# Two attentions and a routed layer on one core: sums moved to the end of DVE's group, one score product over all keys, memory operands of 128 rows, and ACT's copies ahead of its exponentials

## The chip, the cores and the metric

One core of a Trainium2 chip runs the whole kernel. The metric is device time in microseconds (us), the median of three runs. PE is the matrix engine, PEld its weight loads, DVE the vector engine, ACT the scalar engine, POOL the GpSimd engine, SP the queue that starts most transfers. PSUM is where PE writes: 8 banks of 128 rows by 512 floats, called `bank[:, n, :]` here.

## The reference

One decoder layer on x of 2 rows by 512 tokens by 128 features, in float32.

```python
# 1: causal self attention, 16 heads of 8, with a clipped relative bias
logits = where(causal, (q @ k.T + bias) * scale, -inf)     # bias[i, j] = q[i] . rel_key[clip(j - i + 255, 0, 255)]
x = layernorm(x + softmax(logits) @ v @ Wo + bo)
# 2: cross attention, 16 heads of 64, keys and values from x itself and from 32 memories per row
k = concat([xn @ Wk, memories @ Wm]); v = concat([xn @ Wv, memories @ Wm])
x = layernorm(x + softmax(q @ k.T * scale) @ v @ Wo + bo)
# 3: each token goes to one of 8 experts, with a capacity of 128
x = layernorm(x + gate * (expert(x) + b))
```

## The kernel before

Every engine runs its own list of instructions in the order in which the Python code issues them; semaphores tie the lists together (`wait_ge`). No planner moves anything, so the order on an engine is the order of the loops for that engine.

**The first attention** works in 32 groups (`gg`, 16 per row of x, `g = gg % 16`) of 32 queries. A group has four tiles of 8 queries by 16 heads, 128 rows each. A tile's scores go to bank 0 to 3, over the 32(g + 1) keys that causality leaves. Where the tile's first query is past 256, `scores_a` makes them in three products: far keys (L618), near keys (L619), and the relative bias over the near keys added to the second (L620); up to there, in two (L619, L620). A float32 product appears as two matmul records with a weight load each; a transpose as one. DVE takes the maximum (`max_a`, L942), ACT the exponential (`exp_a`, L441), PE transposes the probabilities in one to four chunks of 128 keys (`transposes_a`, L559) into banks 4 and 5 by turns, and a chunk is copied out by DVE where its running number is even (L1078), by ACT where it is odd (L411 into `probT_a`). A chunk's transposes wait for the copy of the chunk two before it.

`pv_a(gg)` multiplies by the values (L658), behind a small product (L650) that spreads the reciprocals of the sums over the heads. DVE makes those reciprocals in `recip_a(gg)` (L948, L950: the pair below), and `take_out(gg)` (L1029, L1032, L1034: the three sums below) takes the result from bank 6. PE's `pv_a(gg)` waits for `recip_a(gg)` and for `take_out(gg - 1)`.

The engines are staggered. In iteration `gg` PE does the scores of group gg + 1, tile 0; `pv_a(gg - 1)`; then for t = 0 to 3 the scores of group gg + 1, tile t + 1, and the transposes of group gg, chunk t. DVE does in the same iteration `max_a(gg + 1, 0)`, then for each t `max_a(gg + 1, t + 1)` and, if it is DVE's, the copy of chunk t; `recip_a(gg)` and `take_out(gg - 1)` stand at t = 0, behind the second maximum. ACT has `exp_a(gg + 1, t + 1)` and then its copy of chunk t. POOL builds the operands of a later group. In groups 16 to 28 other work of the first row of x (projection out, norms, first pieces of the second attention) stands at the head of iterations.

**The second attention** has 64 units (8 pairs of heads by 4 tiles of 128 queries, for 2 rows of x). A unit on PE: eight transposes of 128 by 128 and one of 64 columns by 128 (the memories' probabilities, L805 through the helper at L559), the scores of the unit after next (L726, operands of 64 rows), a piece of the next pair's projections (L686 to L688, L703 and L704, or L709; L787 in the last pair), the product of the memories (L844, `vm_pair` and `probTm` of 64 rows), and the product with the values (L847, results of 64 rows). DVE copies one head's transposes and the memories' (L1095), ACT the other head's.

**The rest** (from about 549 us on) is the routed layer.

Of the kernel before, what the change touches and what calls it, by code (L numbers as in the profile page):

```python
# [27 lines left out]
P = 128  # L28
NB, S, E = 2, 512, 128
# [8 lines left out]
GT = GI // QI  # L38
# [58 lines left out]
def decoder_layer(nc, x, ctx, wq, bq, wk, bk, wv, bv, wo, bo, rel, ln_g, ln_b, xwq, xwkv, xwm, xwo, xbo,  # L97
                  wg, we, be, out):
    with ExitStack() as stack:
# [78 lines left out]
        v_pair = [sb(f"v_pair{k}", [P, T, P]) for k in range(2)]  # L178
        vm_pair = [sb(f"vm_pair{k}", [2 * M, P]) for k in range(2)]
        prob_b = [sb(f"prob_b{i}", [P, 2, KEYS]) for i in range(2)]  # L180
        stat_b = sb("stat_b", [P, 2, 3, 2])
        probT_b = [sb(f"probT_b{h}", [P, T, P]) for h in range(2)]
        probTm = sb("probTm", [2 * M, P])
        outT_b = sb("outT_b", [P, NP, S])
# [224 lines left out]
        def _(act):  # L409
# [67 lines left out]
            for gg in range(NB * G):  # L477
# [19 lines left out]
                for t in range(GT):  # L497
                    if gg + 1 < NB * G and t < GT - 1:
                        exp_a(gg + 1, t + 1)
                    if gg == NB * G - 1 and t < 2:  # L500
                        exp_b(0, t)
                    n = gg // G * NTR + TR0[gg % G] + t
                    if t < chunks(gg % G) and n % 2 == 1:
                        rows_n = min(P, GI * (gg % G + 1) - P * t)
                        act.wait_ge(pe_tra, n + 1)
                        copy(probT_a[0:rows_n, t, :], bank[0:rows_n, 5, :], a_eva)


# [48 lines left out]
        def _(pe):  # L557
# [45 lines left out]
            def scores_a(gg, t):  # L603
                b, g = gg // G, gg % G
                if t == 0:
                    pe.wait_ge(g_build, 2 * (gg + 1))
                if g == 0 and t == 0:
                    pe.wait_ge(v_prep, b * 3 + 2)
                if gg == 0 and t == 0:
                    pe.wait_ge(ld_toep, 16 * QI)  # L610
                if gg > 0:
                    pe.wait_ge(a_expa, GT * (gg - 1) + t + 1)
                n = GI * (g + 1)
                q0 = GI * g + QI * t
                tile = slice(QI * t, QI * (t + 1))
                near = max(0, q0 - REL)
                if near:
                    pe.matmul(bank[:, t, 0:near], q_heads[gg % 2][:, tile, :], kT[b][:, 0:near], start=True, stop=True)  # L618
                pe.matmul(bank[:, t, near:n], q_heads[gg % 2][:, tile, :], kT[b][:, near:n], start=True, stop=False)  # L619
                pe.matmul(bank[:, t, near:n], q_pos[gg % 2][:, tile, :], toep[:, WIN - q0 + near:WIN - q0 + n],  # L620
                          start=False, stop=True).then_inc(pe_sa, 1)

# [167 lines left out]
            def unit(u):  # L790
# [6 lines left out]
                for h in range(2):  # L797
# [4 lines left out]
                    if h == 1:  # L802
                        if u > 0:
                            pe.wait_ge(a_ob, u)
                        last = transpose_to(bank[0:2 * M, 6, P:2 * P],  # L805
                                            prob_b[u % 2][:].rearrange("p h n -> p (h n)")[:, S:S + 2 * M])
                    last.then_inc(pe_trb, 1)
# [103 lines left out]
        def _(dve):  # L911
# [133 lines left out]
            for gg in range(NB * G):  # L1045
# [21 lines left out]
                for t in range(GT):  # L1067
                    if gg + 1 < NB * G and t < GT - 1:
                        max_a(gg + 1, t + 1)
                    if t == 0:  # L1070
                        recip_a(gg)
                    if t == 0 and gg > 0:
                        take_out(gg - 1)
                    n = b * NTR + TR0[g] + t
# [4 lines left out]
                    if gg == NB * G - 1 and t < 2:  # L1079
                        max_b(0, t)  # L1080
            recip_b(0)
            take_out(NB * G - 1)
# [4 lines left out]
            def unit(u):  # L1087
# [6 lines left out]
                dve.wait_ge(pe_trb, u * 2 + 2)  # L1094
                dve.tensor_copy(probTm[:], bank[0:2 * M, 6, P:2 * P]).then_inc(v_evm, 1)  # L1095
                if it < 2 and pg + 1 < NB * NP:
# [143 lines left out]
```

## Time and profile before

| | us |
|---|---|
| median of 3 runs (lowest, highest) | 591.08 (590.34, 594.02) |
| the profiled execution, its own time | 589.01 |
| its span | 586.6 |
| PE busy, DVE, ACT, POOL | 536.4, 345.0, 280.7, 205.8 |

A span is counted from the first to the last instruction that the profile shows; the execution's own time is 2.4 us longer. The timeline views give each instruction's start and length; instructions of a kind that follow each other are one line with a count. A matmul's length includes its way through the array, so the distance between two starts, and not the length, is what PE spends on a record.

### The profile page before, as it was taken

How to read it: one execution, taken by the hardware profiler on the slowest of the kernel's cores; microseconds unless marked ns; L12 is line 12 of the kernel's file. 1: busy time of each engine (PE TensorE's matmuls, PEld its weight loads, DVE VectorE, ACT ScalarE, POOL GpSimd, SP SyncE). 2: the span in 40 equal slices, each digit the busy share in tenths (PEclk: the TensorE clock that was granted, in tenths of full speed). 3: DMA queues.
4: the chain of work that ended last, by engine and by line, in shares of the span. 5: the costliest groups of instructions: out<-in, count | busy, mean ns of one | idle time of the engine just before them, and what ended most of it. 6: DMA issues, size and time to landing. Idle time of an engine off the chain costs nothing.

```text
span 586.6 us, 11919 instructions
## 1 busy us (share of the span) xinstructions
PE 536.4 (91%) x4727; PEld 427.4 (73%) x4727; DVE 345.0 (59%) x975; ACT 280.7 (48%) x777; POOL 205.8 (35%) x256
## 2 busy tenths in 40 slices
PE   4589999999999999789999999999999999999882
PEld 2567888778787877567777777777777777778540
DVE  2134655457865645686666676564666765663267
ACT  2233354444454444445565556652655565554142
POOL 4415433335543230242433343332333333432034
PEclk9567999999999999899999999999999999999897
DMA  3755550000000000000000000000000000000001
GB/s 96 95 74 113 73 64 2 1 1 2 1 0 2 1 20 1 1 20 1 19 20 20 15 7 19 19 19 1 20 20 14 6 19 20 1 1 2 0 0 36
DMA packets 19416, 12.41 MB, mean 21 GB/s; under 512 B 2585, under 2 KB 18146, under 8 KB 19362
## 3 DMA queue, kind: packets, MB, share of 16 engines
q1 hardware_dynamic: 18962, 11.52, 10.9%
q8 instruction: 37, 0.61, 0.4%
q10 hardware_dynamic: 400, 0.15, 0.1%
q14 instruction: 17, 0.14, 0.1%
HBM read 10.47 MB, written 1.05 MB: 20 GB/s over the span
## 4 chain that ended last, share of the span: by engine, by line
PE 70%; DVE 17%; DMA 5%; ACT 3%; issue 2%; SPq 1%; POOL 1%; POOLq 0%; DVEq 0%; ACTq 0%
PE bank L559 14%; PE bank L847 10%; PE bank L619 7%; PE bank L620 6%; PE bank L726 6%; DMA q_rep<-q_scratch 4%; PE bank L844 4%; PE bank L658 4%; DVE probT_b L1091 4%; PE bank L709 3%; PE bank L618 2%; PE bank L686 2%; DVE stat_a L942 2%; PE bank L869 2%; DVE k_low L998 2%
## 5 line engine op out<-in xcount | busy, mean ns | idle before, releaser
L353 POOL TENSOR_SCALAR prob_b<-prob_b,stat_b 128x544 f32<-128x544 f32 x128 | 90.5, 720 | 192.4 <-DVE stat_b L1023 192.3
L458 ACT ACTIVATE prob_b<-bank,stat_b 128x544 f32<-128x544 f32 x128 | 90.3, 710 | 78.4 <-DVE stat_b L1017 78.4
L441 ACT ACTIVATE prob_a<-bank,stat_a 128x32 f32<-128x32 f32 (+15 forms) x128 | 62.2, 487 | 127.2 <-DVE stat_a L942 127.0
L942 DVE TENSOR_REDUCE stat_a<-bank 128x1 f32<-128x32 f32 (+15 forms) x128 | 55.3, 438 | 92.1 <-PE bank L620 91.6
L1017 DVE TENSOR_REDUCE stat_b<-bank 128x1 f32<-128x544 f32 x128 | 86.8, 720 | 15.6 <-PE bank L726 15.4
L1091 DVE COPY probT_b<-bank 128x512 f32<-128x512 f32 x64 | 44.3, 692 | 83.5 <-PE bank L559 83.5
L619 PE MATMUL bank<-kT,q_heads 128*128 128x288 f32 (+11 forms) x256 | 76.8, 385 | 14.3 <-POOL q_pos L337 13.6
L559 PE MATMUL bank<-ident,prob_b 128*128 128x128 f32 (+1 forms) x576 | 77.4, 279 | 0.5 <-ACT outT_b L411 0.5
L620 PE MATMUL bank<-toep,q_pos 128*128 128x288 f32 (+11 forms) x256 | 73.9, 373 | 0.0
L324 POOL TENSOR_TENSOR q_heads<-qT,head_mask 128x512 f32<-128x512 f32 x32 | 33.7, 1054 | 108.2 <-PE bank L620 106.0
L847 PE MATMUL bank<-probT_b,v_pair 128*64 128x128 f32 x1024 | 70.0, 279 | 0.0
L559 PEld LDWEIGHTS bank<-ident,prob_b 128*128 128x128 f32 (+1 forms) x576 | 60.0, 137 | 12.1 <-issue 10.8
L847 PEld LDWEIGHTS bank<-probT_b,v_pair 128*64 128x64 f32 x1024 | 54.6, 136 | 7.7
L411 ACT ACTIVATE probT_b<-bank 128x512 f32<-128x512 f32 x64 | 38.3, 599 | 45.4 <-PE bank L559 45.4
L619 PEld LDWEIGHTS bank<-kT,q_heads 128*128 128x128 f32 x256 | 45.1, 212 | 19.9 <-issue 13.2
L559 PE MATMUL bank<-ident,prob_a 128*128 128x128 f32 (+3 forms) x320 | 50.3, 282 | 4.9 <-ACT probT_a L411 4.6
L620 PEld LDWEIGHTS bank<-toep,q_pos 128*128 128x128 f32 x256 | 50.3, 212 | 5.8
L559 PEld LDWEIGHTS bank<-ident,prob_a 128*128 128x128 f32 (+3 forms) x320 | 38.7, 137 | 14.7 <-ACT probT_a L411 6.5
L337 POOL TENSOR_TENSOR q_pos<-q_rep,head_mask 64x512 f32<-64x512 f32 x32 | 42.5, 1327 | 18.6 <-DMA q_rep<-q_scratch 17.3
L726 PE MATMUL bank<-k_high,q_high 64*128 64x272 f32 x256 | 43.8, 339 | 1.2 <-ACT prob_b L458 1.2
L726 PE MATMUL bank<-k_low,q_high 64*128 64x272 f32 x256 | 37.0, 286 | 0.0
L726 PE MATMUL bank<-k_high,q_low 64*128 64x272 f32 x256 | 36.9, 286 | 0.0
(161 smaller groups left out, 810.5 us busy)
## 6 DMA issues: line engine op xcount, KB each, us to landing
q_rep<-q_scratch SPq DMA_DIRECT2D x8, 256.0 KB
w_pair<-in_L_xattn_Wkv SPq DMA_DIRECT2D x32, 64.0 KB, 2.1
q_rep<-q_scratch SPq DMA_DIRECT2D x8, 192.0 KB
w_pair<-in_L_xattn_Wq SPq DMA_DIRECT2D x16, 64.0 KB, 2.0
w_pair<-in_L_xattn_Wm SPq DMA_DIRECT2D x16, 64.0 KB, 2.1
x_sb<-in_x SPq DMA_DIRECT2D x2, 256.0 KB, 3.3
q_rep<-q_scratch SPq DMA_DIRECT2D x8, 64.0 KB
xwo_sb<-in_L_xattn_Wo SPq DMA_DIRECT2D x1, 512.0 KB
```

What stands on the lines that cost most here:

```text
L337: pool.tensor_tensor(q_pos[k][0:n].rearrange("p (t i) h -> p t i h", i=QI), rep, pick, ALU.mult).then_inc(g_build, 1)
L353: pool.tensor_scalar(row, row, stat_b[:, u % 2, 2, h:h + 1], 1.0, ALU.mult, ALU.mult).then_inc(g_nb, 1)
L441: act.activation(prob_a[gg % 2][:, t, 0:n], bank[:, t, 0:n], ACT.Exp, bias=stat_a[:, 0, gg % 2, t:t + 1], scale=1.0, accum_out=stat_a[:, 1 ...
L458: act.activation(prob_b[u % 2][:, h, :].rearrange("p (c n) -> p c n", c=2), bank[:, 2 * h:2 * h + 2, 0:KH], ACT.Exp, bias=stat_b[:, u % 2, ...
L559: return pe.transpose(out, in_, ident[0:k, 0:k])
L619: pe.matmul(bank[:, t, near:n], q_heads[gg % 2][:, tile, :], kT[b][:, near:n], start=True, stop=False)
L620: pe.matmul(bank[:, t, near:n], q_pos[gg % 2][:, tile, :], toep[:, WIN - q0 + near:WIN - q0 + n], start=False, stop=True).then_inc(pe_sa, 1)
L726: last = pe.matmul(bank[:, 2 * h + c, 0:KH], q[k][OWN[h], tile], key[k][OWN[h], keys], start=(n == 0), stop=(n == 2))
L847: last = pe.matmul(bank[OWN[h], 6, 0:P], v_pair[k][:, c, OWN[h]], probT_b[h][:, c, :], start=False, stop=(c == T - 1), tile_position=(0, X ...
L942: dve.tensor_reduce(stat_a[:, 0, gg % 2, t:t + 1], bank[:, t, 0:GI * (gg % G + 1)], AX.X, ALU.max, negate=True).then_inc(v_maxa, 1)
L1017: dve.tensor_reduce(stat_b[:, u % 2, 0, h:h + 1], bank[:, 2 * h:2 * h + 2, 0:KH], AX.XY, ALU.max, negate=True).then_inc(v_maxb, 1)
L1091: dve.tensor_copy(probT_b[0][:], bank[:, 4, :].rearrange("p (c n) -> p c n", n=P)).then_inc(v_evb, 1)
```

## The change

Four edits. (1) On DVE, `recip_a` and `take_out` move from t = 0 to behind all maxima and copies of the iteration. (2) `scores_a` makes one product over all keys where there were two, and the bias is added to the near ones as before. (3) The transpose of the memories' probabilities takes 128 columns (the 64 behind the memories' are other keys' probabilities), its copy and the memory product have 128 rows, and the rows 64 to 127 of `vm_pair` stay zero. (4) On ACT, in each t, the copy of a chunk stands ahead of the exponential of tile t + 1.

```diff
--- before.py
+++ after.py
@@ -176,11 +176,11 @@
         k_high = [sb(f"k_high{k}", [P, KEYS + M], F32R) for k in range(2)]
         k_low = [sb(f"k_low{k}", [P, KEYS + M], F32R) for k in range(2)]
         v_pair = [sb(f"v_pair{k}", [P, T, P]) for k in range(2)]
-        vm_pair = [sb(f"vm_pair{k}", [2 * M, P]) for k in range(2)]
+        vm_pair = [sb(f"vm_pair{k}", [P, P]) for k in range(2)]
         prob_b = [sb(f"prob_b{i}", [P, 2, KEYS]) for i in range(2)]
         stat_b = sb("stat_b", [P, 2, 3, 2])
         probT_b = [sb(f"probT_b{h}", [P, T, P]) for h in range(2)]
-        probTm = sb("probTm", [2 * M, P])
+        probTm = sb("probTm", [P, P])
         outT_b = sb("outT_b", [P, NP, S])
 
         x2T = sb("x2T", [P, TT * P])
@@ -495,15 +495,15 @@
                 if gg + 1 < NB * G:
                     exp_a(gg + 1, 0)
                 for t in range(GT):
-                    if gg + 1 < NB * G and t < GT - 1:
-                        exp_a(gg + 1, t + 1)
-                    if gg == NB * G - 1 and t < 2:
-                        exp_b(0, t)
                     n = gg // G * NTR + TR0[gg % G] + t
                     if t < chunks(gg % G) and n % 2 == 1:
                         rows_n = min(P, GI * (gg % G + 1) - P * t)
                         act.wait_ge(pe_tra, n + 1)
                         copy(probT_a[0:rows_n, t, :], bank[0:rows_n, 5, :], a_eva)
+                    if gg + 1 < NB * G and t < GT - 1:
+                        exp_a(gg + 1, t + 1)
+                    if gg == NB * G - 1 and t < 2:
+                        exp_b(0, t)
 
 
             def unit(u):
@@ -614,11 +614,10 @@
                 q0 = GI * g + QI * t
                 tile = slice(QI * t, QI * (t + 1))
                 near = max(0, q0 - REL)
-                if near:
-                    pe.matmul(bank[:, t, 0:near], q_heads[gg % 2][:, tile, :], kT[b][:, 0:near], start=True, stop=True)
-                pe.matmul(bank[:, t, near:n], q_heads[gg % 2][:, tile, :], kT[b][:, near:n], start=True, stop=False)
+                pe.matmul(bank[:, t, 0:n], q_heads[gg % 2][:, tile, :], kT[b][:, 0:n], start=True, stop=False,
+                          skip_group_check=True)
                 pe.matmul(bank[:, t, near:n], q_pos[gg % 2][:, tile, :], toep[:, WIN - q0 + near:WIN - q0 + n],
-                          start=False, stop=True).then_inc(pe_sa, 1)
+                          start=False, stop=True, skip_group_check=True).then_inc(pe_sa, 1)
 
             def evacuated(n):
 
@@ -802,8 +801,8 @@
                     if h == 1:
                         if u > 0:
                             pe.wait_ge(a_ob, u)
-                        last = transpose_to(bank[0:2 * M, 6, P:2 * P],
-                                            prob_b[u % 2][:].rearrange("p h n -> p (h n)")[:, S:S + 2 * M])
+                        last = transpose_to(bank[:, 6, P:2 * P],
+                                            prob_b[u % 2][:].rearrange("p h n -> p (h n)")[:, S:S + P])
                     last.then_inc(pe_trb, 1)
 
                 if u + 2 < NB * NU:
@@ -1067,10 +1066,6 @@
                 for t in range(GT):
                     if gg + 1 < NB * G and t < GT - 1:
                         max_a(gg + 1, t + 1)
-                    if t == 0:
-                        recip_a(gg)
-                    if t == 0 and gg > 0:
-                        take_out(gg - 1)
                     n = b * NTR + TR0[g] + t
                     if t < chunks(g) and n % 2 == 0:
                         rows_n = min(P, GI * (g + 1) - P * t)
@@ -1078,6 +1073,9 @@
                         dve.tensor_copy(probT_a[0:rows_n, t, :], bank[0:rows_n, 4, :]).then_inc(v_eva, 1)
                     if gg == NB * G - 1 and t < 2:
                         max_b(0, t)
+                recip_a(gg)
+                if gg > 0:
+                    take_out(gg - 1)
             recip_b(0)
             take_out(NB * G - 1)
             for h in range(2):
@@ -1092,7 +1090,7 @@
                 if u + 1 < NB * NU:
                     recip_b(u + 1)
                 dve.wait_ge(pe_trb, u * 2 + 2)
-                dve.tensor_copy(probTm[:], bank[0:2 * M, 6, P:2 * P]).then_inc(v_evm, 1)
+                dve.tensor_copy(probTm[:], bank[:, 6, P:2 * P]).then_inc(v_evm, 1)
                 if it < 2 and pg + 1 < NB * NP:
                     piece(pg + 1, (Q, K)[it])
                 if u + 2 < NB * NU:
```

DVE's list, groups without other work in them, where a chunk of 128 keys and one of 96 are taken out by DVE and ACT. `stat_a<-bank` is a maximum, `stat_a<-stat_a` and `recip_pos` the pair, `o_masked`, `o_sum` and `outT_a` the sums. Before:

```order
L942 TENSOR_REDUCE stat_a<-bank 128x1 [waits pe_scores_a] x2
L948 RECIPROCAL stat_a<-stat_a 128x4 [waits a_exp_a]
L950 TENSOR_TENSOR recip_pos<-stat_a,same_pos 128x32 [waits v_recip_a]
L1029 TENSOR_TENSOR o_masked<-bank,quad_mask 128x128 [waits pe_pv_a]
L1032 TENSOR_REDUCE o_sum<-o_masked 128x32 [waits v_out_a]
L1034 TENSOR_TENSOR outT_a<-bank,o_sum 128x32 [waits v_out_a]
L1078 COPY probT_a<-bank 128x512 [waits pe_transposed_a]
L942 TENSOR_REDUCE stat_a<-bank 128x1 [waits pe_scores_a] x4
```

and of the change:

```order
L941 TENSOR_REDUCE stat_a<-bank 128x1 [waits pe_scores_a] x2
L1073 COPY probT_a<-bank 128x512 [waits pe_transposed_a]
L941 TENSOR_REDUCE stat_a<-bank 128x1 [waits pe_scores_a] x2
L947 RECIPROCAL stat_a<-stat_a 128x4 [waits a_exp_a]
L949 TENSOR_TENSOR recip_pos<-stat_a,same_pos 128x32 [waits v_recip_a]
L1028 TENSOR_TENSOR o_masked<-bank,quad_mask 128x128 [waits pe_pv_a]
L1031 TENSOR_REDUCE o_sum<-o_masked 128x32 [waits v_out_a]
L1033 TENSOR_TENSOR outT_a<-bank,o_sum 128x32 [waits v_out_a]
```

The five instructions now stand behind the fourth maximum, which waits for the group's last scores; the copy and two maxima stand ahead of them.

PE's list at the product that waits for them, in the change (L617 and L619 are the two products of a score tile, L649 and L657 those of `pv_a`):

```order
L617 MATMUL bank<-kT,q_heads 128x352 [waits a_exp_a,g_build]
L619 MATMUL bank<-toep,q_pos 128x288
L649 MATMUL bank<-recip_pos,spread 128x32 [waits v_recip_a,v_out_a]
L657 MATMUL bank<-probT_a,v_sb 32x128 [waits v_evac_a]
```

Its order is that of before, with one score product fewer.

ACT's list late in the first row of x. Before:

```order
L441 ACTIVATE prob_a,stat_a<-bank,stat_a 128x480 [waits v_max_a] x3
L411 ACTIVATE probT_a<-bank 128x512 [waits pe_transposed_a]
L441 ACTIVATE prob_a,stat_a<-bank,stat_a 128x480 [waits v_max_a]
L411 ACTIVATE probT_a<-bank 64x512 [waits pe_transposed_a]
L441 ACTIVATE prob_a,stat_a<-bank,stat_a 128x512 [waits v_max_a] x3
```

and of the change:

```order
L441 ACTIVATE prob_a,stat_a<-bank,stat_a 128x480 [waits v_max_a] x2
L411 ACTIVATE probT_a<-bank 128x512 [waits pe_transposed_a]
L441 ACTIVATE prob_a,stat_a<-bank,stat_a 128x480 [waits v_max_a] x2
L411 ACTIVATE probT_a<-bank 64x512 [waits pe_transposed_a]
L441 ACTIVATE prob_a,stat_a<-bank,stat_a 128x512 [waits v_max_a] x2
```

The first copy moved ahead of the third exponential.

## Rows read from the trace of the kernel before

**Rows 1.** The page: busy time by engine; the chain that ended last, by engine.

```profile
PE 536.4 (91%) x4727; PEld 427.4 (73%) x4727; DVE 345.0 (59%) x975; ACT 280.7 (48%) x777; POOL 205.8 (35%) x256
...
PE 70%; DVE 17%; DMA 5%; ACT 3%; issue 2%; SPq 1%; POOL 1%; POOLq 0%; DVEq 0%; ACTq 0%
```

**Rows 2.** Busy time by stretch: stretch, length, each engine's busy time, clock, DMA.

```profile
60.00:245.00 185.00, 176.91 (x1553) 147.28 (x1553) 111.08 (x319) 86.01 (x258) 64.27 (x56) 0.99 0.09 13
245.00:549.00 304.00, 294.51 (x2868) 233.71 (x2865) 191.49 (x489) 166.33 (x420) 104.79 (x145) 1.00 0.05 13
```

**Rows 3.** Timeline of PE (start, length, line, operation, count) around one group's product.

```profile
58.76 0.60 PE L559 MATMUL bank<-ident,prob_a 128*128 128x128 f32 x4
...
61.15 0.59 PE L619 MATMUL bank<-kT,q_heads 128*128 128x256 f32 x2
...
62.01 0.30 PE L650 MATMUL bank<-recip_pos,spread 128*128 128x32 f32 x2
```

**Rows 4.** Timeline of DVE in the same group: maximum, pair, sums, copy.

```profile
58.96 0.39 DVE L942 TENSOR_REDUCE stat_a<-bank 128x1 f32<-128x224 f32 x1 [1.41 <-PE bank L620]
59.26 0.17 DVE L948 RECIPROCAL stat_a<-stat_a 128x4 f32<-128x4 f32 x1
...
60.22 0.19 DVE L1034 TENSOR_TENSOR outT_a<-bank,o_sum 128x32 f32<-128x32 f32 x1
60.32 0.68 DVE L1078 COPY probT_a<-bank 128x512 f32<-128x512 f32 x1
```

**Rows 5.** Chain of waits in a late group (start, length, what).

```profile
220.10 0.59 DVE probT_a L1078
...
222.05 0.50 ACT probT_a L411
```

**Rows 6.** Timeline of PE: a product that waited for ACT's copy.

```profile
157.63 0.42 PE L658 MATMUL bank<-probT_a,v_sb 32*32 32x128 f32 x8 [0.85 <-ACT probT_a L411]
```

**Rows 7.** Timeline of PE: the first tile that waits for loaded queries.

```profile
45.20 0.90 PE L619 MATMUL bank<-kT,q_heads 128*128 128x160 f32 x2 [3.95 <-POOL q_pos L337]
```

**Rows 8.** Timeline of DVE: a norm at the head of a group.

```profile
151.05 2.94 DVE L967 TENSOR_SCALAR x<-z,moments,rstd 128x128 f32<-128x128 f32 x4
```

**Rows 9.** Timeline of PE: transposes of a fourth chunk behind those of the third.

```profile
221.59 0.60 PE L559 MATMUL bank<-ident,prob_a 128*128 128x128 f32 x4
222.59 0.62 PE L559 MATMUL bank<-ident,prob_a 128*64 128x128 f32 x4 [0.41 <-ACT probT_a L411]
```

**Rows 10.** Timeline of PE: two products of one score tile.

```profile
69.20 0.39 PE L618 MATMUL bank<-kT,q_heads 128*128 128x8 f32 x2
69.44 0.72 PE L619 MATMUL bank<-kT,q_heads 128*128 128x280 f32 x2
```

**Rows 11.** Timeline of PE: two units of the second attention.

```profile
441.14 0.39 PE L687 MATMUL bank<-q_rep 128*128 128x512 f32 x1
441.37 0.40 PE L688 MATMUL bank<-q_rep 128*128 128x512 f32 x1
441.69 0.48 PE L844 MATMUL bank<-probTm,vm_pair 64*128 64x128 f32 x2
442.11 1.09 PE L847 MATMUL bank<-probT_b,v_pair 128*64 128x128 f32 x16
...
445.76 0.43 PE L704 MATMUL bank<-w_pair,ctxT 128*64 128x128 f32 x2
446.12 0.48 PE L844 MATMUL bank<-probTm,vm_pair 64*128 64x128 f32 x2
```

**Rows 12.** Timeline of PE: the memory product behind two other neighbours.

```profile
526.30 0.28 PE L726 MATMUL bank<-k_high,q_low 64*128 64x272 f32 x2
526.43 0.44 PE L844 MATMUL bank<-probTm,vm_pair 64*128 64x128 f32 x2
...
530.29 1.83 PE L787 MATMUL bank<-xwo_sb,outT_b 128*128 128x128 f32 x14
532.04 0.48 PE L844 MATMUL bank<-probTm,vm_pair 64*128 64x128 f32 x2
```

## The prediction, made before the changed kernel ran

> **What bounds the kernel now.** I first read the page's busy line and the chain of waits: PE is busy 91% of the span and holds 70% of the chain [rows 1], so what PE waits for and what its records cost comes first. Then busy time by stretch [rows 2]: in the first attention (60 to 245 us) PE is busy 177 of 185 us, in the second (245 to 549) 295 of 304, at a granted clock of 0.99 and 1.00, its 2.4 GHz level. In both DVE has 60% and ACT 46 to 55%. PE leads; the others have room, unless their order makes PE wait. Then PE's and DVE's timelines, in which the distance between starts is PE's cost.
>
> **Edit 1, the sums last.** In the kernel before, the pair and the sums run while PE has other work. Now they stand behind the fourth maximum, and PE needs them for `pv_a` one score tile after it has left the group's last. In a group with 224 keys DVE starts a maximum 0.20 us after PE has moved on from a tile (58.76 to 58.96), the pair starts 0.30 later, the third sum ends at 60.41, 1.15 after that [rows 3, 4]. PE starts again 0.04 after a releaser (ACT's copy over at 222.55 [rows 5], the transposes at 222.59 [rows 9]); where it must load weights and the operands of two more semaphores come in, I take 0.15. So PE can start L650 0.20 + 0.30 + 1.15 + 0.15 = 1.80 us after leaving the last tile. What it has to do until then is one tile: 61.15 to 62.01, 0.86 [rows 3]. It stands still 0.9 us where it did not before.
>
> By the same sum, per group: a maximum grows by about 0.1 us per 100 keys, so the need is 1.6 us at 64 keys, 1.8 at 256, 2.1 at 512; where DVE takes out the last or the last but one chunk behind the maximum, 0.6 more (0.59 in the chain, rows 5). PE's cover is a tile of 0.45 us at 96 keys to 1.34 at 512, 0.44 for each chunk of transposes that follows the last tile, and any extra piece at the head of the iteration.
> - Groups 0 to 2 wait for the queries' transfer at 45.20 anyway [rows 7]: 0. Groups 3 to 7: 1.1 + 0.1 + 0.9 + 0 + 0.8 = 3.0 (the small ones have a projection as cover).
> - Groups 16 to 23, the second row of x: 1.3 (here the projection out waits for the sums), 1.2, 0.65, 1.1, 0.05, 0.9, 0.85, 0.4 = 6.4. The 0.65 and the 0.05 are net: DVE has norms at the head of these (2.94 us in one [rows 8]), which makes its sums later still, but PE waited there before too, as the 0.85 at 157.63 [rows 6].
> - Groups 8 to 11: 0.6 + 0.3 + 0.5 + 0.3 = 1.7; groups 24 to 27, with pieces as cover, 0.5.
> - Groups 12 to 15: 0.15 + 0.4 + 1.45 + 1.25 = 3.3 (behind the last two come tiles of 32 and 64 keys, 0.4 us, and no more cover); 28 to 30: 1.6.
>
> Together **+16.5 us** in some 24 groups. Bounds: with 0.05 for the restart and a maximum that starts at once, 0.3 less in each, +10; with the queue of DVE 0.2 longer in each, +21.
>
> **What edits 1 and 4 give back.** In late groups the chain runs from DVE's copy (220.10), which the sums held up, over a maximum and an exponential to ACT's copy (222.05) [rows 5], and from there to the fourth chunk's transposes: four transposes take 0.44, but the starts are 1.00 apart (221.59, 222.59), so 0.56 is lost [rows 9]. With the sums gone from DVE's middle and the copy ahead of the exponential this wait goes, in 3 groups of the first row and 2 of the second (the sixth is inside the wait of group 30), and two of 0.4 and 0.5 in group 15: **-3.8**. ACT's delayed exponentials cost nothing: the next reader of one is a whole iteration away, and only the fourth is read within one, behind `pv_a`. The last group of all has one exponential of the second attention ahead of its copy instead of two, 0.7 us sooner, but its product then waits for DVE's sums: 0.
>
> **Edit 2, one product.** The columns are the same, so where both parts are long nothing changes. 256 columns cost 0.215 per record (four in 0.86, rows 3), but a part of 8 columns takes 0.24 us for its two (69.20 to 69.44 [rows 10]): the floor is about 0.11 per record, its weight load. A near edge moves by 8 keys per tile; merging saves 0.11 - 0.0067k per record for the k-th tile up to k = 16, 0.87 us in sum, times 2 records and 2 rows of x: 3.5. The rest saves nothing. **-3.5**, at most 0.1 more for each of the 62 tiles, -9.7, at least 0.
>
> **Edit 3, memories at 128 rows.** PE pays for changing the shape of its operands. L844 (64 rows) behind L688 (128 rows) comes 0.32 after it, where L688 is 0.23 behind L687; its own two records take 0.42, to 442.11 [rows 11]. Fourteen records of L787 take 1.75, 0.125 each, the last with its exit into L844 [rows 12]. Behind L726, also 64 rows, L844 comes after 0.13 [rows 12], the same as L726's own rhythm. So entry costs 0.09 to 0.10 and the first pair 0.10 over two times 0.11: with 128 rows both go, 0.19. Not where L844 stands behind L704, whose result has 64 rows (445.76 to 446.12, 0.36, rows 11): a change of columns seems to cost the same, so a quarter of the 64 units keeps it, as it keeps the exit into L847. 48 units less one that waits for DVE and one behind L726, which now pays 0.13: 46 x 0.19 - 0.13 = **-8.7**. The transposes' width costs nothing in PE (its records follow at 0.11 whatever the width) and the copy's time goes by columns. In the K and MEM pieces PE waits for DVE, but counted from the unit's first transposes, so those waits move along. Bounds: 0, if rows are not what costs, and -18, if rows alone cost (all 64 units 0.19, and the exit 0.09 as well).
>
> The Trainium skill speaks against this edit: "TensorE: Matmul & The Clock Gate", section "LDWEIGHTS (loading the stationary operand)", has the weight load go by columns and not by rows, so 64 and 128 rows cost the same. By that rule the edit is worth nothing and the sum is 8.7 us more. The loads' lengths don't contradict it; the starts around L844 do.
>
> **The sum.** 589.0 (the profiled execution, 586.6 of span and 2.4 around it) + 16.5 - 3.8 - 3.5 - 8.7 = 589.5. The median of the three runs is 2.1 above the profiled one; against it the forecast is **591.5 us**, no change. A measurement of this kernel tells about 1%, 6 us, from none: faster is below 585, slower above 597.
>
> **Rivals.**
> - *Rows alone cost.* Edit 3 gives 18, not 8.7: 582. For it: L844 behind L726. Against: L704, of 128 rows and 64 columns, does not come off cheaper. 10%.
> - *PE has more cover than I count,* because DVE's sums overlap the restart and groups with norms get their old waits back in full; edit 1 costs 8, not 16.5: 583. For it: 0.15 for the restart is above the two rows that I have. Against: every step from tile to third sum is in one timeline. 12%.
> - *Slower: edit 3 buys nothing,* since L844's delay belongs to PSUM's bank 6 or to the order of the records, not to its rows. Place: L844 in every unit; price 8.7 lost, 600; it decides from 5 us on. For it: every first pair behind a product of another kind looks slow, whatever its rows. Against: 0.13 behind L726. 12%.
> - *Slower: DVE falls behind for good.* The sums no longer run in its idle time, and in groups 16 to 23 with the norms the delay is carried to the next group: edit 1 costs 23, 598. 10%.
> - *The waits don't appear,* edit 1 costs nothing, and the rest is gained: 575. Against: the order of the lists leaves no other way. 3%.
>
> The forecast itself (585.5 to 597) has 53%. **The range**, 582 to 600, takes in the forecast, both near rivals and nearly all of the slower ones. Faster by over 1%: the first two rivals and the last for the most part, 21%; slower, 22%; within 1%, 57%.
>
> **What would show it.** In PE's timeline an idle of about 1 us ahead of L649 in groups 17, 19, 21, 22 and 5, released by DVE's third sum; no idle ahead of the fourth chunk's transposes; no score product of 8 to 120 columns, and 0.24 us less at the first of them; L843 coming 0.11 behind L786 and 0.23 behind L687, its pair 0.22; L843 behind L703 still at 0.36. In the stretches, the first attention 9 us longer, the second 9 shorter. The forecast is wrong if either half is missing: they cancel, and it rests on both sizes.

## The result: 616.2 us, slower

The changed kernel takes **616.23 us** in the median (609.02 to 619.98), the kernel before 590.71 beside it (589.36 to 594.24): a ratio of 1.038, 95% interval 1.031 to 1.045. The ratio compares the means of the executions, without the changed kernel's slowest (619.98, a slower state of the chip), so it is not the quotient of the two medians. The forecast of no change, 591.5 us, is wrong, and so is its range, which ended at 600. The profiled execution of the changed kernel took 611.5 us, 22.5 more than the one of before.

The page of the changed kernel, busy time by engine, then the chain by engine; below them the stretches of [rows 2] and one that is new.

```profile
PE 537.7 (88%) x4603; PEld 420.4 (69%) x4603; DVE 361.0 (59%) x975; ACT 281.7 (46%) x777; POOL 205.7 (34%) x256
...
PE 68%; DVE 20%; DMA 5%; issue 2%; SPq 1%; POOL 1%; ACT 1%; POOLq 0%; DVEq 0%; ACTq 0%
```

```profile
60.00:245.00 185.00, 162.46 (x1206) 121.72 (x1205) 108.52 (x284) 75.08 (x230) 61.53 (x53) 0.94 0.11 14
245.00:549.00 304.00, 290.84 (x2887) 236.07 (x2886) 201.73 (x513) 170.41 (x430) 102.89 (x141) 0.99 0.05 13
143.90:167.80 23.90, 20.80 (x128) 19.07 (x124) 8.83 (x27) 5.97 (x25) 5.31 (x5) 0.50 0.01 1
```

PE has 124 records fewer, as edit 2 says. In the first attention PE is busy 162 of 185 us where it was 177, and DVE's busy time has grown by 16 us in all, though no instruction was added. The third row is a stretch of 23.9 us at a granted clock of 0.50, the 1.2 GHz level. The kernel before had none of that between 60 and 238 us.

The second attention did what was forecast. PE's timeline around one memory product, to be laid beside [rows 11]:

```profile
302.05 0.39 PE L686 MATMUL bank<-q_rep 128*128 128x512 f32 x1
302.28 0.40 PE L687 MATMUL bank<-q_rep 128*128 128x512 f32 x1
302.52 0.38 PE L843 MATMUL bank<-probTm,vm_pair 128*128 128x128 f32 x2
302.83 1.09 PE L846 MATMUL bank<-probT_b,v_pair 128*64 128x128 f32 x16
...
454.87 0.43 PE L703 MATMUL bank<-w_pair,ctxT 128*64 128x128 f32 x2
455.24 0.49 PE L843 MATMUL bank<-probTm,vm_pair 128*128 128x128 f32 x2
```

L843 stands 0.24 behind L687 (0.32 before) and its two records take 0.31 (0.42 before); behind L703, whose result has 64 rows, it still stands 0.37 behind. So the loss is all ahead of it. The first memory product starts at 279.40 us, in the kernel before at 248.64: **30.8 us** later, where the forecast had 9.2. PE's waits by releaser in the changed kernel name the place:

```profile
PE bank L649 <- DVE outT_a L1033: 25.2, 25, 2.2
```

These are 25 waits, 25.2 us together, ahead of the small product L649 of `pv_a`, which the kernel before did not have. The forecast put the group of 224 keys at 0.9 us of idle. In the trace it is 1.12, and one later group has 2.22. The same group as in [rows 3, 4], on PE, on DVE and on POOL:

```profile
64.98 0.59 PE L617 MATMUL bank<-kT,q_heads 128*128 128x256 f32 x2
65.41 0.59 PE L619 MATMUL bank<-toep,q_pos 128*128 128x256 f32 x2
67.13 0.41 PE L649 MATMUL bank<-recip_pos,spread 128*128 128x32 f32 x2 [1.12 <-DVE outT_a L1033]
```

```profile
65.18 0.39 DVE L941 TENSOR_REDUCE stat_a<-bank 128x1 f32<-128x224 f32 x1 [0.81 <-PE bank L619]
65.49 0.17 DVE L947 RECIPROCAL stat_a<-stat_a 128x4 f32<-128x4 f32 x1
65.69 0.64 DVE L949 TENSOR_TENSOR recip_pos<-stat_a,same_pos 128x32 f32<-128x32 f32 x1
66.25 0.28 DVE L1028 TENSOR_TENSOR o_masked<-bank,quad_mask 128x128 f32<-128x128 f32 x1
...
66.89 0.19 DVE L1033 TENSOR_TENSOR outT_a<-bank,o_sum 128x32 f32<-128x32 f32 x1
```

```profile
65.23 1.05 POOL L324 TENSOR_TENSOR q_heads<-qT,head_mask 128x512 f32<-128x512 f32 x1 [4.12 <-PE bank L619]
66.24 1.32 POOL L337 TENSOR_TENSOR q_pos<-q_rep,head_mask 64x512 f32<-64x512 f32 x1
```

Each step of DVE has about the length that the forecast gave it but one: the pair's second instruction, L949, takes 0.64 us. In the kernel before (L950) the 32 of them take 6.3 us, 0.196 each. Here they take 23.1:

```profile
L949 DVE TENSOR_TENSOR recip_pos<-stat_a,same_pos 128x32 f32<-128x32 f32 x32 | 23.1, 722 | 1.1
```

It ends as POOL's `q_heads` build ends, at 66.3. POOL builds the operands of a later group as soon as PE has made the last scores of this one, the same event on which DVE's fourth maximum waits. Edit 1 put the pair right behind that maximum, and so inside POOL's build. Where DVE copies a chunk between maximum and pair, the pair falls into the second build, and the hold is longer (POOL's `q_pos` runs here from 130.32 for 1.33):

```profile
130.39 1.31 DVE L949 TENSOR_TENSOR recip_pos<-stat_a,same_pos 128x32 f32<-128x32 f32 x1
```

That, and the stretch at 1.2 GHz, became the theory: POOL's build holds up the pair, PE's idle grows, and with it comes the low clock. The rivals were that edit 1's chain is longer for another reason, and that the losses lie in edits 2 to 4.

### The profile page after: what moved, and what is told of

It is laid out like the page before. It is cut to its first block, busy times and chain, and to the rows that moved or that the text cites. A ratio compares the mean times of both kernels' runs of the same rounds, so it can differ in the third digit from the quotient of the medians.

```text
span 609.8 us, 11671 instructions
## 1 busy us (share of the span) xinstructions
PE 537.7 (88%) x4603; PEld 420.4 (69%) x4603; DVE 361.0 (59%) x975; ACT 281.7 (46%) x777; POOL 205.7 (34%) x256
## 3 DMA queue, kind: packets, MB, share of 16 engines
HBM read 10.47 MB, written 1.05 MB: 19 GB/s over the span
## 4 chain that ended last, share of the span: by engine, by line
PE 68%; DVE 20%; DMA 5%; issue 2%; SPq 1%; POOL 1%; ACT 1%; POOLq 0%; DVEq 0%; ACTq 0%
PE bank L559 14%; PE bank L846 11%; PE bank L617 9%; PE bank L619 6%; PE bank L725 5%; DMA q_rep<-q_scratch 5%; PE bank L657 4%; DVE recip_pos L949 3%; DVE probT_b L1089 3%; PE bank L843 3%; PE bank L708 3%; PE bank L685 2%; PE bank L649 2%; DVE stat_a L941 2%; DVE k_low L997 1%
## 5 line engine op out<-in xcount | busy, mean ns | idle before, releaser
L617 PE MATMUL bank<-kT,q_heads 128*128 128x32 f32 (+15 forms) x256 | 92.0, 445 | 14.9 <-POOL q_pos L337 14.9
L1016 DVE TENSOR_REDUCE stat_b<-bank 128x1 f32<-128x544 f32 x128 | 86.8, 719 | 15.7 <-PE bank L725 15.4
L559 PE MATMUL bank<-ident,prob_b 128*128 128x128 f32 x576 | 78.6, 281 | 0.3 <-DVE outT_a L1033 0.2
L619 PE MATMUL bank<-toep,q_pos 128*128 128x288 f32 (+11 forms) x256 | 75.9, 382 | 0.0
L559 PEld LDWEIGHTS bank<-ident,prob_b 128*128 128x128 f32 x576 | 62.9, 141 | 12.8 <-issue 11.2
L619 PEld LDWEIGHTS bank<-toep,q_pos 128*128 128x128 f32 x256 | 52.3, 221 | 19.1 <-issue 12.7
L617 PEld LDWEIGHTS bank<-kT,q_heads 128*128 128x128 f32 x256 | 46.1, 221 | 25.3 <-issue 16.8
L559 PEld LDWEIGHTS bank<-ident,prob_a 128*128 128x128 f32 (+3 forms) x320 | 41.3, 144 | 9.2 <-ACT probT_a L411 1.4
L411 ACT ACTIVATE probT_a<-bank 128x512 f32<-128x512 f32 (+3 forms) x40 | 23.7, 592 | 31.7 <-PE bank L559 31.7
```

Source lines behind the costliest of these rows:

```text
L411: act.activation(out, in_, ACT.Copy).then_inc(done, 1)
L559: return pe.transpose(out, in_, ident[0:k, 0:k])
L617: pe.matmul(bank[:, t, 0:n], q_heads[gg % 2][:, tile, :], kT[b][:, 0:n], start=True, stop=False, skip_group_check=True)
L1016: dve.tensor_reduce(stat_b[:, u % 2, 0, h:h + 1], bank[:, 2 * h:2 * h + 2, 0:KH], AX.XY, ALU.max, negate=True).then_inc(v_maxb, 1)
```

## The experiments

The measure for the first attention is the time on PE's timeline from one group's spread product (L649, before L650) to a later group's. It leaves out the start of the program, whose transfers move everything by some us from execution to execution: the product of group 3 starts at 51.8 us in the profile of before and at 53.8 to 56.4 in every other kernel.

Of the 30.8 us, 3.1 are there at the product of group 3 (54.9 against 51.8), 29.2 come up to that of group 31, and behind it 1.5 are won back; on these see edit 4 alone.

| us between spread products | group 3 to 14 | 14 to 18 | 18 to 31 | sum |
|---|---|---|---|---|
| before | 78.2 | 17.3 | 91.0 | 186.6 |
| the change | 87.6 | 31.4 | 96.7 | 215.8 |
| without edit 1 | 74.6 | 16.8 | 86.2 | 177.7 |
| edit 1 alone | 89.1 | 34.7 | 98.5 | 222.3 |
| POOL waits for the pair | 80.4 | 20.5 | 93.6 | 194.5 |
| PE kept busy in groups 14 to 21 | 87.7 | 23.3 | 96.8 | 207.8 |
| pair early, sums last | 77.6 | 19.2 | 89.4 | 186.2 |
| mask in PSUM | 80.3 | 20.3 | 92.3 | 192.8 |
| pair and sums in the middle | 74.6 | 19.1 | 88.5 | 182.2 |
| sums behind DVE's copy | 74.6 | 17.6 | 86.6 | 178.8 |
| edit 4 alone | 76.4 | 16.8 | 88.1 | 181.3 |
| edit 2 alone | 76.4 | 17.3 | 89.2 | 182.9 |
| edit 3 alone | 78.2 | 17.3 | 91.4 | 187.0 |

### Edits 2 to 4 without edit 1

```diff
+                    if t == 0:
+                        recip_a(gg)
+                    if t == 0 and gg > 0:
+                        take_out(gg - 1)
...
-                recip_a(gg)
-                if gg > 0:
-                    take_out(gg - 1)
```

> The change without edit 1 (the pair and the sums stay at t = 0). If edit 1 alone is what lost the time, and edits 2 to 4 gave what the sum said (3.5 for the product, 8.3 for the memories, some 3 for the waits of the fourth chunks), this run takes 576 us, 0.975 of before, the clock stays at its upper level between 60 and 230 us, and the first memory product L843 starts near 242 us instead of 279. The rival, that the other edits brought the loss or the lower clock too (the longer products, ACT's order), expects over 588 us and a stretch of the lower clock around 145 us.

Measured: 571.13 us (569.81 to 573.58), ratio 0.968 (0.963 to 0.972), no stretch at 1.2 GHz in the first attention from group 3 on, and the pair's second instruction at its old length. So edits 2 to 4 don't bring the loss. The run gained 5 us more than was put down for the three other edits, so one of them was mis-sized too.

```profile
60.00:245.00 185.00, 179.92 (x1515) 136.66 (x1507) 117.67 (x342) 91.75 (x269) 68.33 (x61) 1.00 0.09 14
```

### Edit 1 alone

The same lines the other way round, in the kernel before.

> The kernel before with edit 1 alone. If edit 1 is the whole loss, its pairs (L950) take 0.2 to 1.3 us where they took 0.19, the clock falls in the small groups of the second row, and the time is 620 to 627 us, more than the whole change, since the gains are missing. The rival, that the loss comes from edit 1 together with edit 4's later exponentials, expects 600 to 610.

Measured: 629.76 us (625.11 to 631.20), ratio 1.065 (1.058 to 1.072), 3 us above the expected range. The pair's second instruction has its 23.1 us here too, and the clock is at 1.2 GHz for 34.1 us from 145.0 on. Edit 1 needs none of the others to do its harm.

### POOL waits for the pair

```diff
                 if gg >= 2:
                     pool.wait_ge(pe_sa, GT * (gg - 1))
+                if gg >= 3:
+                    pool.wait_ge(v_rca, 2 * (gg - 2))
```

> The whole change, and POOL's build of a group also waits until DVE's pair of the group before is done; it then starts some 0.6 us later. Theory: POOL's build starts on the same signal as the pair and holds it back, because both read SBUF twice; with the wait L949 takes 0.19 us again in all groups, the wait of PE ahead of L649 is 0.35 to 1.1 us shorter in some 27 groups, and the time is 12 to 16 us lower, 600 to 604 (less if the clock still falls). Rival: the pair is slow for another reason (its own semaphore, ACT's late write of the sum), L949 stays at a median of 0.7 and the time within 3 us of the change.

Measured: 590.86 us (587.54 to 592.97), ratio 1.000 (0.997 to 1.003). A wait added to POOL makes the changed kernel 25 us faster. That is 9 to 13 us under what was expected: with the hold the stretch at 1.2 GHz went as well, whose price the next run shows by itself. A short one, 3.4 us from 244.4 on in group 31, is new; that group takes 1.3 us more here than in the mask's run further down. Both runs have an idle of 1.6 us ahead of group 30's product, and only here the clock falls behind it: one idle's length alone doesn't decide it. The same place on DVE and POOL (this kernel's lines are 2 higher):

```profile
65.71 0.17 DVE L949 RECIPROCAL stat_a<-stat_a 128x4 f32<-128x4 f32 x1
65.91 0.19 DVE L951 TENSOR_TENSOR recip_pos<-stat_a,same_pos 128x32 f32<-128x32 f32 x1
66.02 0.28 DVE L1030 TENSOR_TENSOR o_masked<-bank,quad_mask 128x128 f32<-128x128 f32 x1
...
66.25 1.06 POOL L326 TENSOR_TENSOR q_heads<-qT,head_mask 128x512 f32<-128x512 f32 x1 [3.66 <-PE bank L621]
```

```profile
60.00:245.00 185.00, 172.58 (x1380) 126.42 (x1378) 107.87 (x310) 83.23 (x253) 64.94 (x55) 1.00 0.10 14
```

### PE kept busy while it would wait

```diff
+            def filler(gg, n):
...
+                for i in range(n):
+                    transpose_to(bank[:, 7, 0:P], ident[:])
...
+                if 14 <= gg <= 21 and gg != 16:
+                    filler(gg, 16 if gg == 14 else 8)
```

Group 16 has its 16 transposes ahead of the projection out.

> The whole change, with 8 or 16 transposes of the identity into a bank that nobody reads put in front of the waits of PE in groups 14 to 21, 0.9 to 1.8 us each. Theory: the lower clock between 143 and 167 us follows from PE's idle time in these groups, so it stays up, PE's records there take half, and the run is 7 to 10 us faster than the change, 606 to 609. Rival: the clock falls whatever PE does there, or the fillers reach past the waits and cost their own time: 616 or more, and a lower level at the same place.

Measured: 608.28 us (606.07 to 608.79), ratio 1.029 (1.025 to 1.034). The pair is held as before (0.70 us in the median). Groups 3 to 14 and 18 to 31 take what they took in the change, but 14 to 18 take 23.3 us instead of 31.4, at full clock:

```profile
143.00:168.00 25.00, 21.68 (x244) 19.29 (x242) 16.10 (x55) 7.99 (x37) 10.83 (x10) 1.00 0.01 2
```

So 8 us of the loss are the clock's, and PE's idle time is what brings it down there: useless work in that time keeps it up. It stays up as well in the runs below in which the idle stretches of these groups are shorter (in the mask's run 1.5 us at most).

### The pair early, only the sums last

```diff
+                    if t == 0:
+                        recip_a(gg)
...
-                recip_a(gg)
```

> The whole change, but the pair (recip_a, its second instruction included) stays where it was, at the head of DVE's iteration; only the three sums stand last. Theory (the pair's second instruction, with two operands in SBUF, is what POOL's build holds up): the pair takes 0.19 again, the sums, whose large operand lies in PSUM, keep their length beside POOL, and PE's start after leaving the last tile is earlier than with the pair last and free by the pair's own 0.4 us, 1.4 instead of 1.8. The end of the first attention then comes up to 8 us before that of the run in which POOL waited (258.8): first product with the memories near 252 to 255, no stretch at 1.2 GHz, time 583 to 588. Rival (POOL holds up whatever DVE does at that place, the sums too): the sums grow by 0.4 to 0.6, and the time stays above 600.

Measured: 581.12 us (579.36 to 583.05), ratio 0.984 (0.979 to 0.990), 2 us under the expected range. POOL is not held back here, and its build starts at 65.61, but the sums run beside it at their old lengths:

```profile
65.56 0.39 DVE L941 TENSOR_REDUCE stat_a<-bank 128x1 f32<-128x224 f32 x1 [0.79 <-PE bank L619]
65.87 0.28 DVE L1028 TENSOR_TENSOR o_masked<-bank,quad_mask 128x128 f32<-128x128 f32 x1
66.19 0.29 DVE L1031 TENSOR_REDUCE o_sum<-o_masked 128x32 f32<-128x128 f32 x1
66.51 0.19 DVE L1033 TENSOR_TENSOR outT_a<-bank,o_sum 128x32 f32<-128x32 f32 x1
```

The first product with the memories starts at 250.89, no stretch at 1.2 GHz lies ahead of it from group 3 on, and the rival, that POOL holds up whatever DVE does at this place, falls. PE goes on at 66.75, 1.39 after it left the tile.

### Pair and sums in the middle

Edits 2 to 4, with pair and sums behind DVE's copy at t = 1, ahead of the fourth maximum.

```diff
+                    if t == 1:
+                        recip_a(gg)
+                        if gg > 0:
+                            take_out(gg - 1)
```

> Edits 2 to 4, with pair and sums neither first nor last: behind DVE's copy of the second place of the loop, ahead of the fourth maximum. Theory: DVE's copy of the group's first chunk is no longer behind the sums, the sums are over well before PE leaves the last tile, and POOL's build has not begun, so the pair takes 0.19. The waits of 0.3 to 0.7 us that are left in groups 12 to 15 and 28 to 31 of the run without edit 1 (571.1) shrink, about 2 us in all: 568 to 571. Rival (the fourth maximum, now behind the sums, makes PE wait at the next group's first products or at the fourth chunk instead): 572 to 577.

Measured: 575.02 us (573.26 to 579.67), ratio 0.975 (0.968 to 0.981): the rival's number. The trace shows three things in groups 16 to 20, where other work (a norm, the residual) delays DVE: the sums are late for PE by up to 1.5 us, in one group the pair comes so late that it meets POOL after all (1.05 us at 147.07), and 3.4 us at 1.2 GHz follow at 150.2. Groups 3 to 14 and 21 to 31 gain nothing over the run without edit 1 but 0.1 us in group 21, and group 15 gains 0.4, so most of what I hoped to gain in the late groups wasn't there either.

### Edit 3 alone and edit 4 alone

The diffs are those parts of the change.

> The kernel before with edit 3 alone. By the prediction's term, 8.7 us less: 582. From the second attention's pitch in the changed kernel (3.67 us less over 27 units, 0.136 each) 8.2 to 8.5 less. Rival (part of that comes from PE's different start into the second attention, not from the rows): under 5 less, 586 or more.

Measured: 583.30 us (580.78 to 585.44), ratio 0.988 (0.982 to 0.993). From the first memory product to the last 288.71 us, before 296.95: -8.2. That takes in no start into the attention, so the rival (under 5) falls.

> The kernel before with edit 4 alone, ACT's copy ahead of its next exponential. The run without edit 1 gained 19.9 us; edits 2 and 3 were put at 3.5 and 8.7, so 7 to 8 us are left for edit 4, which the prediction put at 3.8 together with edit 1. Theory (ACT's copy was late in more groups than the five counted): 583 to 585, the gain lies ahead of the first product with the memories (248.64 before, 242 here). Rival (edit 2 gains more than 3.5, since the near part was also paid where both parts are long): edit 4 alone gives 4 or less, 587 or more.

Measured: 585.08 us (582.41 to 586.26), ratio 0.989 (0.983 to 0.996). The first attention is 5.3 us shorter in the table, and by the spread products' distances the gain sits in nine places: 0.6 in groups 12, 13, 14, 28, 29 and 30, 0.5 in 15, 0.9 in 21, 0.2 in 31.

Behind group 31's product there is more, which the table leaves out: from there to the first product with the memories it takes 8.74 us here and 10.25 in the kernel before. The kernel before has a stretch at 1.2 GHz right there, 3.4 us from 238.40 on (it is why the 0.99 of [rows 2] is not 1.00), behind PE's wait for ACT's last copy:

```profile
237.89 0.68 PE L559 MATMUL bank<-ident,prob_a 128*128 128x128 f32 x4 [1.81 <-ACT probT_a L411]
...
238.40:241.80 3.40, 3.40 (x46) 2.86 (x46) 0.77 (x3) 0.60 (x1) 0.67 (x1) 0.50 0.00 0
```

With edit 4 the wait is 1.12 and the clock stays up. All four traces without edit 4 have such a stretch within 1 us of that product and take 9.8 to 10.3 us from it; the nine with edit 4 have none there and take 8.6 to 8.9. So edit 4 is worth 6.8 us up to the second attention, 1.5 of them behind the table's end.

### Edit 2 alone

> The kernel before with edit 2 alone, one score product with all keys. By the prediction's term 3.5 us less: 587.3 beside 590.8. What the other runs leave for it agrees: counted from the same product of group 3 to the first product with the memories, the run without edit 1 took 10.5 us less than the kernel before and the run with edit 4 alone 6.8 less, which leaves 3.7. Rival (what the run without edit 1 gained beyond the single terms comes from edit 2, since merging also saves where both parts are long): 583 or less.

Measured: 588.02 us (586.54 to 590.64), ratio 0.993 (0.991 to 0.996), 3.6 us in the table: 0.76, 0.55, 0.33 and 0.12 in groups 7 to 10 and the same in 23 to 26. The forecast's formula gives 0.75, 0.53, 0.32 and 0.10 there, and the rival falls. With edit 4's 5.3 it makes 8.9, just what the kernel without edit 1 shows (186.6 to 177.7).

### The sums behind DVE's copy

Edits 2 to 4, with the pair where it was and the sums one place later.

```diff
+                    if t == 0:
+                        recip_a(gg)
...
                         dve.tensor_copy(probT_a[0:rows_n, t, :], bank[0:rows_n, 4, :]).then_inc(v_eva, 1)
+                    if t == 0 and gg > 0:
+                        take_out(gg - 1)
```

> Edits 2 to 4, with the pair at the head of DVE's iteration as before and the three sums behind DVE's copy of the group's first chunk instead of ahead of it. Theory: the copy starts 0.76 us sooner in groups whose first chunk is DVE's, the sums are still over before PE's next product out, so the waits of 0.3 to 0.7 us that the run without edit 1 still has there in groups 12 to 15 and 28 to 31 shrink: 569 to 571. Rival (in the run with pair and sums further back, 575.0, it was the sums' later place alone that cost 4.9 us, through the maxima behind them): 573 or more here too.

Measured: 575.14 us (570.73 to 578.16), ratio 0.970 (0.966 to 0.974): the time is the rival's, 569 to 571 is missed, and the ratio is not told apart from the 0.968 without edit 1. By the table it gains 0.4 in group 15, as meant, and 0.4 in 19, but loses 0.5 to 0.6 in each of groups 16, 18 and 20 and 0.4 in 31, 1.2 in all. Its profiled execution also had 13.7 us at 1.2 GHz from 536.5 on, behind the second attention's last memory product (531.0), in the routed layer; why is open.

### The mask in PSUM

```diff
-            dve.tensor_reduce(same_pos[:], ident[:].rearrange("p (i h) -> p i h", h=H), AX.X, ALU.add).then_inc(v_set, 1)
+            dve.tensor_reduce(bank[:, 6, 3 * P:3 * P + QI], ident[:].rearrange("p (i h) -> p i h", h=H), AX.X, ALU.add).then_inc(v_set, 1)
...
-                                  same_pos[:].unsqueeze(1).broadcast_to([P, GT, QI]), ALU.mult).then_inc(v_rca, 1)
+                                  bank[:, 6, 3 * P:3 * P + QI].unsqueeze(1).broadcast_to([P, GT, QI]), ALU.mult).then_inc(v_rca, 1)
```

> The whole change, POOL as it was, but the small mask that the pair's second instruction multiplies by lies in PSUM instead of SBUF, so that this instruction has one operand in SBUF, not two; order, shape and result are the same. Theory (DVE's instruction with two operands in SBUF can't run beside POOL's build, which reads two): the instruction takes about 0.2 us in all 32 groups though it starts inside q_heads' or q_pos's build as before, PE leaves the last tile and starts its next product 1.65 to 1.85 us later instead of 2.15 to 2.21, no stretch at 1.2 GHz falls in groups 15 to 17, and the time is that of the run in which POOL waited, 588 to 592. Rival (it is held by its place behind POOL's start, whatever its operands): 0.6 to 1.3 us each as before, 610 to 618.

The values' projection goes through the whole of that bank at the start, so the mask is overwritten and the kernel multiplies by other numbers than it should; number, shapes and order of the instructions are those of the change. Measured: 591.59 us (588.72 to 597.32), ratio 1.002 (0.998 to 1.006). POOL is untouched, the instruction stands in the same place inside its build, and takes 0.19 in all 32 groups (6.0 us together); the granted clock is 1.00 from group 3 to the second attention:

```profile
66.09 0.19 DVE L949 TENSOR_TENSOR recip_pos<-stat_a,bank 128x32 f32<-128x32 f32 x1
...
67.08 0.41 PE L649 MATMUL bank<-recip_pos,spread 128*128 128x32 f32 x2 [0.67 <-DVE outT_a L1033]
...
65.62 1.05 POOL L324 TENSOR_TENSOR q_heads<-qT,head_mask 128x512 f32<-128x512 f32 x1 [3.62 <-PE bank L619]
```

This settles what holds the pair: not its place, not a semaphore, but that it reads two operands from SBUF while POOL reads SBUF too. The change's own trace agrees: in groups 29 to 31, for which POOL has nothing left to build, L949 takes 0.19, and in group 24, where it starts at the same time as POOL's `q_pos` (211.47), it takes 0.19 and POOL's build 1.37 instead of 1.32 to 1.34. The Trainium skill says so: "SBUF — State Buffer", section "Who interferes with whom", has a DVE instruction with two SBUF inputs and a GpSimd instruction that reads SBUF contend for one port, which whoever comes first keeps for its whole instruction. By that rule L949 waits till the running build is over, and the traces agree (0.64 and 1.31 us against 0.19, ends within 0.1 us of the builds' ends).

## Why the prediction was wrong, step by step

**The step that failed is edit 1's term**, in its line "the third sum ends at 60.41, 1.15 after that". The 1.15 us from the pair's start to the third sum's end was read where the pair ran alone and carried to a place where POOL works. The forecast does not ask what POOL does at that time, nor what an instruction beside it reads: the hold stood at nothing without a reason. From the product of group 3 to that of group 31, in us (the 1.1 that the forecast had for group 3 itself lies ahead of it and is left out; the mask's run shows 0.82 of idle there):

| | forecast | measured | from |
|---|---|---|---|
| edit 1 without POOL's hold | +15.4 | +15.2 | mask in PSUM less without edit 1 |
| POOL's hold of the pair | 0 | +14.9 | PE kept busy less mask in PSUM |
| 1.2 GHz in groups 15 to 18 | 0 | +8.0 | the change less PE kept busy |
| edit 4 | -3.8 | -5.3 | edit 4 alone |
| edit 2 | -3.5 | -3.6 | edit 2 alone |
| together | +8.1 | +29.2 | 215.8 less 186.6 |

The filler works in the groups around the low clock too, so the border between the hold and the clock is less sharp than between the other rows.

- *Edit 1's mechanism* was right, and its size nearly to the group (0.5 to 0.6 off in 15, 19 and 20). Forecast against mask in PSUM less without edit 1: groups 4 to 7 1.8 and 1.9, 8 to 11 1.7 and 1.8, 12 to 15 3.3 and 2.7, 16 to 23 6.4 and 6.0, 24 to 27 0.5 and 0.5, 28 to 30 1.6 and 2.2. Of the 15.2 the sums are 8.6 and the pair 6.6 (pair early less without edit 1). The restart was 0.05 and not 0.15 (66.70 to 66.75 with the pair early; in the change the sums end at 67.08 and PE starts at 67.13), but the product behind it then came 0.34 later instead of 0.23.
- *The hold* makes PE's way from the last tile to L649 2.15 to 2.26 us in groups 3 to 23, whatever the keys, where the pair meets POOL's first build (but for group 16, which has the projection out in between), and 3.4 to 3.7 where it meets the second. From group 4 to 23, and in 26 and 28, that is 0.3 to 1.2 us more than without it, also where the forecast saw 0.3 us of waiting or none; in 24, 25, 27 and 29 to 31 it costs at most 0.1.
- *The clock* is the second term that stood at nothing. PE stands still 2.22 us ahead of 142.54, and at 143.9 the granted clock falls to 1.2 GHz, for three groups of 32 to 96 keys with more such waits (2.14 at 159.75). The granted clock of 0.99 in the first attention [rows 2] was read and then taken for fixed, though the 3.4 us at 1.2 GHz behind it stand in the trace of before: no rival of the forecast had a clock that falls where PE waits. The bound of +21 took in the first term's error, but not two terms that weren't there.
- *Edit 4* was under-counted by 1.5 in the table, and by as much again behind it (the clock of before at 238.4): the sixth wait for a fourth chunk (0.6), which the forecast put inside group 30's, shows with edit 4 alone; the 0.85 at 157.63 [rows 6] was put down to a norm ahead of it on DVE, but it was ACT's copy behind an exponential, and it goes with edit 4 alone; group 31's 0.2 was put at nothing.
- *Edit 2* -3.5 (its own terms add up to 3.4): the times say -3.9 (2.4 to 5.3), the trace -3.6.
- *Edit 3* -8.7 (46 x 0.19 - 0.13 is 8.6): -8.2. The changed kernel's units have it too (27 of them take 118.18 us, before 121.85). The rule of the Trainium skill that spoke against it ("TensorE: Matmul & The Clock Gate", section "LDWEIGHTS (loading the stationary operand)") has only the load's length; the starts decide here.
- *The rivals.* "DVE falls behind for good" had the sign, but its mechanism and its 598 don't fit: nothing is carried from group to group: PE's way from tile to L649 is 2.21 to 2.22 us in each of groups 18 to 23. With either hindrance taken out (POOL's wait, mask in PSUM) the kernel runs at 590.9 and 591.6, the forecast's 591.5. That it is met to the microsecond is in part luck: from group 3's product on the edits are then worth 15.2 - 5.3 - 3.6 - 8.2 = -1.9 us, and 1.5 less with the clock behind group 31, where the forecast had 15.4 - 3.8 - 3.5 - 8.7 = -0.6.

Open: the changed kernel's other executions took up to 8.5 us more than the profiled one (609.0 to 620.0). The mean granted clock of the whole execution is on record for each: 0.935 to 0.938 in the three longest (617.2 to 620.0), 0.943 to 0.948 in the other three. So more time at 1.2 GHz goes with the longer ones; how much of the 8.5 us it makes, and where it lies, no trace shows. The split into hold and clock is that of the profiled executions.

**The best version** is edits 2 to 4 without edit 1: 571.1 us, 3.2% faster than before and 7.3% faster than the change.

## What to carry to other kernels

When an instruction is moved, look at what runs at its new time on the engine that shares its port, not only at what it waits for: a DVE instruction with two SBUF operands behind the event that also starts POOL is held until POOL's instruction ends, and one operand in PSUM, or a wait on POOL, frees it. An order that makes the leading engine wait costs more than the waits where its work is thin, since the clock can fall there too; so put the last consumer of a stage where its engine is idle, and leave it there if it already is. Size a delay per group from the timeline, and then ask of each step in it whether its neighbour will be the same.

## What the runs showed of the hardware

- A DVE multiply of 128x32 with both operands in SBUF took 0.19 us alone and up to 1.35 beside POOL's multiplies of 1.05 and 1.33; with one operand in PSUM 0.19 beside the same. A reduction (0.29), a reciprocal (0.17) and products with one operand in PSUM (0.28 and 0.19) weren't held beside the same builds.
- The granted clock fell to 0.50 in a stage where PE was busy 20.8 of 23.9 us, behind an idle of 2.2 us; with that idle filled by transposes it stayed at 1.00. In the kernel before it fell for 3.4 us behind an idle of 1.81, and not with edit 4 alone, where that idle is 1.12. Behind an idle of 1.6 it fell in one run and stayed up in another.
- A pair of float32 matmul records of 64 rows amid operands of 128 rows costs 0.19 us more than one of 128 rows, of which one operand's second half is zero (behind L687 0.24 + 0.31 us instead of 0.32 + 0.42). Over 63 units it is 288.71 against 296.95 us, 0.13 each on average; behind a neighbour with a result of 64 rows (L703) the start-to-start distance stays at 0.37 (0.36 before).
